# Second attention: PV in two runs of six key tiles for each unit, and the transposes of the maxima one group earlier

### Which function is being tuned?

```python
B, LQ, D, LK = 32, 56, 256, 1500
x = layer0(x, ctx)                       # cross attention with 16 heads, then an MLP
q = (x @ Wq + bq)                        # 32 heads of 8
k, v = ctx @ Wk + bk, ctx @ Wv + bv      # 8 key and value heads
scores = einsum('bkgld,bksd->bkgls', q, k) * scale + mask
attn = softmax(scores, axis=-1)          # over 1500 keys
out = einsum('bkgls,bksd->bkgld', attn, v)
x = layernorm(out @ Wo + bo + x) * gamma + beta
```

### Which lines change?

PV of the key tiles 0 to 5 runs in group 2 of its unit, and of 6 to 11 in group 0 of the next. `probs` has nine buffers in place of six. The transposes of the maxima and their copy move from group 3 to group 2; key tile 9, the next to use the bank `ex[0]`, waits for that copy.

```diff
@@ -1112,7 +1112,7 @@
     PB = 4
     UB, UPI, NU, NI, NSS = 4, 4 * PB, 4 * B, B // PB, 4
     LEAD = 6
-    NP = 6
+    NP = 9
     VW = ly.hd + 1
     HK = ly.hk
     PROD = slice(64, 112)
@@ -1339,13 +1339,13 @@
                                 t = SLOTS * (UPI * i + v) + 3 * ss + j
                                 act.wait_ge(s_scored, t + 1)
                                 wait(act, s_pv, t + 1 - NP)
-                                nc.scalar.activation(probs[(3 * ss + j) % NP][:], ex[j][:, 0:COLS],
+                                nc.scalar.activation(probs[t % NP][:], ex[j][:, 0:COLS],
                                                      ACT.Exp).then_inc(s_exp, 1)
                         if (u, ss) in KV_AT and batch_in(i, b + 2):
                             copy_kv(i, b, KV_AT[u, ss])
                         if (u, ss) in T_AT and batch_in(i, b + 1):
                             copy_values(i, b, T_AT[u, ss])
-                        if ss == 3 and unit_in(i, v + 1):
+                        if ss == 2 and unit_in(i, v + 1):
                             act.wait_ge(s_mt, UPI * i + v + 2)
                             nc.scalar.copy(stack_q[(v + 1) % 4][0:3].rearrange("p h q -> p (h q)"),
                                            ex[0][0:3, :]).then_inc(s_neg, 1)
@@ -1420,6 +1420,8 @@
             def exp_scores(i, v, slot):
                 s, b = v % 4, v // UB
                 keys = slice(slot * KP, (slot + 1) * KP)
+                if slot == 9:
+                    wait(pe, s_neg, min(UPI * i + v + 2, NU))
                 if slot == 0:
                     pe.wait_ge(s_neg, UPI * i + v + 1)
                     pe.wait_ge(s_mrow[s], 16 * uses(i, v))
@@ -1437,7 +1439,7 @@
 
             def transpose_max(i, w):
                 pe.wait_ge(s_np, UPI * i + w + 1)
-                wait(pe, s_exp, SLOTS * (UPI * i + w) - 2)
+                wait(pe, s_exp, SLOTS * (UPI * i + w) - 5)
                 for pair in range(4):
                     mm = nc.tensor.matmul(ex[0][0:3, pair * 128:(pair + 1) * 128], neg_parts[w % 2][:, pair, :],
                                           identb[:], start=True, stop=True, skip_group_check=True)
@@ -1454,7 +1456,7 @@
                 for j in range(4):
                     mm = nc.tensor.matmul(pv[32 * j:32 * j + VW, 0:2 * LQ],
                                           v_sb[b % 2][0:rows, slot, 2 * (v % UB) + j // 2, :],
-                                          probs[slot % NP][0:rows, 2 * j * LQ:2 * (j + 1) * LQ],
+                                          probs[(SLOTS * (UPI * i + v) + slot) % NP][0:rows, 2 * j * LQ:2 * (j + 1) * LQ],
                                           start=(slot == 0), stop=(slot == SLOTS - 1), skip_group_check=True)
                 mm.then_inc(s_pv, 1)
 
@@ -1498,17 +1500,17 @@
                             project_kv(i, b, KV_AT[u, ss])
                         if (u, ss) in T_AT and batch_in(i, b + 1):
                             transpose_values(i, b, T_AT[u, ss])
-                        if ss == 3 and unit_in(i, v + 1):
+                        if ss == 2 and unit_in(i, v + 1):
                             transpose_max(i, v + 1)
-                        for j in range(3):
-                            if ss > 0 and unit_in(i, v):
-                                use_probs(i, v, 3 * ss - 3 + j)
+                        for j in range(6):
+                            if ss == 2 and unit_in(i, v):
+                                use_probs(i, v, j)
                             if ss == 0 and unit_in(i, v - 1):
-                                use_probs(i, v - 1, SLOTS - 3 + j)
+                                use_probs(i, v - 1, 6 + j)
 
             iterations(pe, body)
-            for j in range(3):
-                use_probs(NI - 1, UPI - 1, SLOTS - 3 + j)
+            for j in range(6):
+                use_probs(NI - 1, UPI - 1, 6 + j)
 
 
 class Chain:
```

### What did one profiled run look like?

How to read it: one execution, slowest core, us unless ns; L and a number is a source line. 1 busy time by engine, 2 the same in 40 slices (tenths; PEclk the granted TensorE clock), 3 DMA queues, 4 the chain that set the end, 5 groups by cost and what they waited for, 6 DMA issues and landing times. The chain is left out here.

```text
span 3538.4 us, 102451 instructions
## 1 busy us (share of the span) xinstructions
PE 3222.8 (91%) x43360; PEld 1946.7 (55%) x43360; DVE 2060.3 (58%) x4800; ACT 1452.9 (41%) x3126; POOL 1402.6 (40%) x1106
## 2 busy tenths in 40 slices
PE   2899999999999999788489999999999999999977
PEld 1466655566666656465245555555555555555556
DVE  4344444444444444324277777777777777777745
ACT  0234333333333333311045555555555555555540
POOL 0655554445444444200153434344343434434300
PEclk7999999999999999978789999999999999999985
DMA  5677767667776666411433343334334433433332
GB/s 136 151 160 164 160 158 159 149 148 165 161 161 157 153 153 153 121 42 37 119 103 94 102 109 93 99 105 109 92 100 109 103 93 103 108 92 100 72 89 73
DMA packets 309777, 420.42 MB, mean 119 GB/s; under 512 B 177160, under 2 KB 212616, under 8 KB 309320
## 3 DMA queue, kind: packets, MB, share of 16 engines
q1 hardware_dynamic: 249944, 396.77, 45.7%
q10 hardware_dynamic: 59376, 17.11, 2.3%
HBM read 159.22 MB, written 25.69 MB: 52 GB/s over the span
## 5 line engine op out<-in xcount | busy, mean ns | idle before, releaser
L1394 DVE CUSTOM_DVE_ANT_0 a_mx<-a_mx,a_mask_f 128x500 f32<-128x500 f32 x1536 | 1000.8, 708 | 411.0 <-PE a_mx L1416 411.0
L1342 ACT ACTIVATE a_probs<-a_ex 128x448 f32<-128x448 f32 x1536 | 725.5, 545 | 622.7 <-PE a_ex L1433 622.7
L984 DVE TENSOR_REDUCE a_neg_max<-a_mx 128x1 f32<-128x1500 f32 x256 | 440.4, 1720 | 609.1 <-PE a_mx L1008 609.1
L1430 PE MATMUL a_ex<-a_i,a_stack_m 120*128 120x448 bf16 x1536 | 549.6, 358 | 0.3 <-ACT a_stack_q L1350 0.3
L1433 PE MATMUL a_ex<-a_stack_q,a_stack_k 112*128 112x224 bf16 x3072 | 549.7, 260 | 0.0
L932 ACT ACTIVATE a_probs<-a_ex 128x448 f32<-128x448 f32 x768 | 363.4, 548 | 411.8 <-PE a_ex L1020 411.7
L1416 PE MATMUL a_mx<-a_stack_k,a_stack_q 48*128 48x500 bf16 x1536 | 428.6, 379 | 38.1 <-DVE a_pair_max L1394 23.5
L1074 PE MATMUL a_pj<-a_ctxt,a_w_sb 128*128 128x512 f32 (+1 forms) x768 | 375.0, 611 | 62.6 <-DVE a_identb L953 37.5
L1060 PE MATMUL a_pj<-a_w_sb,a_ctxt 128*128 128x256 f32 (+1 forms) x1536 | 389.7, 397 | 15.6 <-issue 6.2
L1455 PE MATMUL a_pv<-a_probs,a_v_sb 128*9 128x112 f32 x12288 | 401.6, 260 | 0.0
L1433 PEld LDWEIGHTS a_ex<-a_stack_q,a_stack_k 112*128 112x128 bf16 x3072 | 302.8, 99 | 145.2 <-issue 2.7
(11 more groups left out here) (138 smaller groups left out, 3672.1 us busy)
## 6 DMA issues: line engine op xcount, KB each, us to landing
a_stack_k<-a_k_parts SPq DMA_DIRECT2D x384, 375.0 KB
a_ctxt<-in_ctx_t SPq DMA_DIRECT2D x64, 1500.0 KB, 7.8
a_stack_k<-a_mask_p SPq DMA_DIRECT2D x128, 328.1 KB
a_stack_k<-a_k_parts SPq DMA_DIRECT2D x768, 46.9 KB
a_mask_f<-in_amask SPq DMA_DIRECT2D x64, 328.1 KB
o_t<-a_ot_sb ACTq DMA_DIRECT2D x192, 56.0 KB, 2.3
l_ot<-o_t SPq DMA_DIRECT2D x4, 1792.0 KB, 9.4
a_kmask<-in_kmask SPq DMA_DIRECT2D x32, 187.5 KB, 6.6
```

The source lines that it names most:

```text
L984: nc.vector.tensor_reduce(neg_max[w % 2][:, pair:pair + 1], mx[:, :, 0:CH], AX.XY, ALU.max, negate=True).then_inc(s_mxd, 1)
L1342: nc.scalar.activation(probs[(3 * ss + j) % NP][:], ex[j][:, 0:COLS], ACT.Exp).then_inc(s_exp, 1)
L1394: nc.vector.tensor_tensor_reduce(out=mx[c][:, 0:CH], in0=mx[c][:, 0:CH], in1=mask_f[x][:, c * CH:(c + 1) * CH], scale=1.0, scalar=-3.40282 ...
L1430: nc.tensor.matmul(bank[:, 0:COLS], stack_m[b % 2][0:ROWS_MASK, keys], i2[0:ROWS_MASK, :], start=True, stop=False, skip_group_check=True)
```

### What were the times without the change?

| | |
|---|---|
| time, median of three | 3533.32 us |
| profiled execution | 3540.17 us, span 3538.4 us |
| TensorE busy | 3222.8 us, 91% |
| TensorE weight loads busy | 1946.7 us, 55% |
| VectorE busy | 2060.3 us, 58% |
| ScalarE busy | 1452.9 us, 41% |
| GpSimd busy | 1402.6 us, 40% |

### Did it help?

Run time went down by 1.2%.

The kernel takes 3491.64 us, the median of four runs (3488.42 to 3495.89), against 3533.4 us for the kernel before (the median of four, 3533.19 to 3540.48): a ratio of 0.9878, interval 0.986 to 0.9895, some 42 us less. The forecast was 3506 us in a range from 3486 to 3529: the side and the range held, the gain was half as large again as the 27 us of the sum.

What follows compares the result with a forecast made beforehand. The prediction took TensorE to bound the second attention, busy 590.43 of 600 us. Its terms summed as 3533 - 26 (removed PV runs) - 9 (value transposes) + 8 (waits) = 3506 us, range 3486 to 3529.

Steps and rivals of the forecast that it cites:

- the 27 us of the sum: Whole kernel: forecast gain, 26 us from removed PV runs and 9 us from value transposes, against 8 us of added waits.
- TensorE sets the time in the second attention: Second attention: TensorE is the bound, busy 590.43 of 600 us at granted clock 1.00; ScalarE and DMA queues not ahead.
- A removed run saves one gap of 0.1 us, 26 us in all: TensorE around PV: each of 256 removed runs saves two gaps, one returns between scores and maxima; 26 us saved.
- The value transposes save a gap in 96 places, 9 us: Groups now without PV: value transposes may save a gap in 96 places, some 9 us.
- The waits grow by 8 us: Shortened groups and moved transposes: maximum products may wait for banks, transposes for VectorE's splitting; 8 us added.
- The way to a slower kernel, 0.4 us of waiting for the split in most units: Moved transposes: late splitting costs 0.4 us in each of 128 units, 51 us against 35 saved, 3549 us; slower 0.09.
- The place of the transposes: Transposes of the maxima: come some 2.5 us earlier, right behind VectorE's splitting; counted within the 8 us of waits.

### Why was the prediction right in its sign and low in its size?

The main cause of the gain is that TensorE passes less often between PV (the products of `probs` with the values) and its other products: two PV runs a unit instead of four. Cutting the two runs into four again, with all the work in the same groups and the transposes of the maxima where the change puts them, took 3522.06 us against 3491.64 us, a ratio to the kernel before of 0.996 against 0.9878, which gives back some 29 of the 42 us gained; and the start times showed 0.118 us for an added run, 30 us for 256. The two ways do not measure quite the same: in that kernel VectorE's late split of the maxima also cost less, 0.60 us a batch instead of 0.86, some 8 us in all.

- **TensorE sets the time in the second attention.** This held: it is busy 591.77 of 600 us after the change, at a granted clock of 1.00, and the products themselves last as long as before.
- **A removed run saves one gap of 0.1 us, 26 us in all.** The mechanism held, the size was a little low. Scores followed by maxima start 0.29 us apart, as scores followed by PV did, so one gap stays, as counted; the gap behind PV, 0.12 us, is saved. The two traces give 32 us for this term. The Trainium skill, TensorEngine Tiling (Array Packing), section Key Properties, states that a change of tiling mode drains TensorE. The trace agrees in that a gap of about 0.1 us stands at each change between scores, maxima and PV, and none between the transposes of the maxima and PV, which both write narrow column strips: PV's first products start 0.12 us after the first transpose and 0.05 us before the last. The runs do not show what fills the gap; the weights of the next kind, too, are loaded only as its first product starts (2512.33 and 2512.34 us for maxima in the trace after).
- **The value transposes save a gap in 96 places, 9 us.** This held: 0.299 us from transposes to maxima instead of 0.388 us to PV, 8.5 us.
- **The waits grow by 8 us.** This step failed, in its sign. Maxima behind groups that lost their PV run do wait more for their banks, 0.07 us in 96 places, 7 us. But the wait from the late split of the maxima, read from one step's mean of 767 ns as if it fell on every unit, falls on one unit in four (that step took 0.16 us in nearly all of two units in four, and up to 3.0 us in the one beside the mask's subtraction) and was in the kernel before already: there it held the maxima up, 1.22 us a batch, and now it holds the transposes up, 0.86 us a batch, 11 us less. Together -4 us instead of +8. Moving the transposes alone, with PV in its four runs, gave a ratio of 0.997, and TensorE's idle time ahead of the maxima fell from 23.5 to 4.7 us while 7.1 us came ahead of the transposes.
- **The way to a slower kernel, 0.4 us of waiting for the split in most units.** It did not come: in three units of four the split takes 0.7 to 1.1 us and is there in time. Only where GpSimd's mask operations run does it take 3.4 us or more. With GpSimd's subtraction cut from 1500 columns to 8 the last step of the split fell from 841 to 172 ns in the mean, the wait ahead of the transposes was gone, and the kernel took 3464.37 us. The Trainium skill, GPSIMD Engine Reference, section 1. Specifications, says that GpSimd shares its SBUF interfaces with VectorE and names instructions with two SBUF inputs among those that contend; the trace agrees: the split's TENSOR_TENSOR steps on two SBUF tiles stretched from 0.17 to 3.0 us.
- **The place of the transposes was counted as a cost alone.** It is what lets the longer runs pay. With PV in two runs and the transposes left in the last of a unit's four groups the kernel took 3544.94 us, 8 us more than the kernel before run beside it (3536.63 us): the transposes then stand alone, 0.31 us from their start to the maxima, the next unit's scores wait for ScalarE's 0.56 us copy that a PV run would have covered, and the late split costs some 0.4 us a batch more than in the full change.

That the late split costs less with the transposes earlier goes with another phase between the two engines. In 14 of 28 batches of the kernel before (units 8 to 119), GpSimd's subtraction starts ahead of VectorE's first one; that one then lasts 2.6 to 3.0 us and the last step another 1.4 us, and the last two groups of the unit take 9.03 us in the mean. In the other 14 batches only the last step is held for long, up to 3.0 us, and the two groups take 8.03 us. In the kernel after, none of the 28 batches is of the first kind; with PV in two runs and the transposes left late it is 14 again. What sets that phase was not tried and stays open.

### What carries over to other kernels?

On a TensorE that is full, count the passages between kinds of product and not only the products: grouping runs of one kind saved 0.12 us for each run that went, with no less work. Put small products of the same kind, such as transposes into narrow strips, beside such a run, and ask what now covers the copy behind them: the longer PV runs alone made a kernel slower than the one before (3544.94 against 3536.63 us). A tiny VectorE step that lasts microseconds is worth a look at what GpSimd does in that moment.

### What did the runs show of the hardware that was not expected?

VectorE's subtraction of 128x4 elements, 0.17 us alone, lasted 3.02 us beside GpSimd's 3.04 us TENSOR_TENSOR and ended 0.03 us behind it, and 1.39 us beside a 1.43 us CAST. In the kernel before, the reductions into `pair_max`, whose first input is in PSUM, took 0.71 us each beside GpSimd's next TENSOR_TENSOR (2520.76 to 2523.79 us), as in the mean of all (0.708 us), and the two TENSOR_REDUCE steps at 2516.26 and 2516.34 us ran through in 0.17 and 0.16 us while GpSimd's operation was under way.
